# A graph network on one core: where GpSimd waits for its own gathers in a lap of the ring

### What does this kernel compute?

```python
def _gcn_conv(x, W, b, src, dst, norm, n_nodes):
    h = x @ W
    msg = h[src] * norm[:, None]
    out = jax.ops.segment_sum(msg, dst, num_segments=n_nodes)
    return out + b
...
att = jnp.einsum('ehd,ehd->eh', q[dst], k[src]) / scale
...
alpha = ex / (s[dst] + 1e-16)
msg = (v[src] * alpha[:, :, None]).reshape(-1, D)
aggr = jax.ops.segment_sum(msg, dst, num_segments=n)
```

### Which lines change?

Of the three waits for a landing in a lap, those ahead of the second and the sixth group go. The one ahead of the fourth group moves into that group, ahead of its third gather; it still waits for the third gather of the third group.

```diff
-                    if q % 2 == 1:
-                        pool.wait_ge(landed[q * GC - 2], lap * 16 + 16)
-                        pool.sem_inc(slots_seen, 1)
                     pool.wait_ge(groups_freed, lap * RG + q + 1)
                     pool.sem_inc(slots_seen, 1)
                     for j in range(q * GC, (q + 1) * GC):
+                        if q == RG // 2 and j == q * GC + 2:
+                            pool.wait_ge(landed[q * GC - 2], lap * 16 + 16)
+                            pool.sem_inc(slots_seen, 1)
                         pool.indirect_dma_start(
```

### What did one profiled run look like?

One profiled execution on the slowest core, in us unless ns is written; L12 is line 12 of the kernel. 1 busy time (PEld: TensorE's weight loads), 2 busy tenths in 40 slices (PEclk: granted clock), 3 DMA queues, 4 the chain that ended last, 5 costly groups with the idle time before them and its releaser, 6 DMA issues.

```text
span 7331.1 us, 114366 instructions
## 1 busy us (share of the span) xinstructions
PE 4966.1 (68%) x25539; PEld 3793.7 (52%) x25540; DVE 3877.0 (53%) x10619; ACT 674.5 (9%) x1598; POOL 3379.2 (46%) x3512
## 2 busy tenths in 40 slices
PE   2677656667788778886566556677777556676666
PEld 1121445546666656765454444555565445555555
DVE  8644355662344334443344455666666455666665
ACT  0011000000000000000000000011112100011111
POOL 0000365645555455554655565554443465554442
PEclk9955777769888889997777688888888788887887
DMA  1011322314333333333232343333332344333331
GB/s 45 24 53 64 130 74 84 91 57 138 117 120 121 108 112 114 117 91 115 82 92 84 88 120 113 108 107 99 92 94 74 90 118 116 108 104 97 93 91 53
DMA packets 308014, 695.45 MB, mean 95 GB/s; under 512 B 68843, under 2 KB 118116, under 8 KB 306526
## 3 DMA queue, kind: packets, MB, share of 16 engines
q0 software_dynamic: 146944, 381.90, 18.7%
q10 hardware_dynamic: 94612, 196.31, 7.9%
q1 hardware_dynamic: 66250, 114.82, 5.4%
HBM read 624.93 MB, written 67.83 MB: 94 GB/s over the span
## 4 chain that ended last, share of the span: by engine, by line
PE 32%; DVE 23%; another core or an unknown queue 16%; issue 15%; DVEq 9%; ACT 2%; DMA 1%; ACTq 1%; POOL 1%; SPq 0%; POOLq 0%
PE acc_ps L1902 9%; PE acc_ps L1819 4%; PE bank L1882 4%; PE q_ps L1809 3%; DVE dots L1007 2%; DVE wide L1004 2%; DVE masks L822 2%; DVE even_rows L596 2%; PE bank L1944 2%; PE bank L1867 2%; DVE masks L802 1%; DVE msg L1019 1%; PE q_ps L1790 1%; DVEq L724 1%
## 5 line engine op out<-in xcount | busy, mean ns | idle before, releaser
L1405 POOL DMA_INDIRECT ring<-rows,idx_stage x3360 | 3340.6, 994 | 2573.6 <-issue 1110.9
L1902 PE MATMUL acc_ps<-ring,masks 128*128 x4800 | 1080.4, 375 | 409.4 <-DVE masks L802 322.1
L802 DVE SCALAR_TENSOR_TENSOR masks<-dst_f,neg_first,lane 128x256 f32<-128x256 f32 x1200 | 547.7, 484 | 1366.9 <-PE acc_ps L1902 656.2
L1902 PEld LDWEIGHTS acc_ps<-ring,masks 128*128 128x128 f32 x4800 | 870.2, 224 | 565.6 <-issue 492.2
L1819 PE MATMUL acc_ps<-msg,masks 128*128 x3904 | 693.1, 331 | 692.1 <-DVE msg L1019 579.4
L1819 PEld LDWEIGHTS acc_ps<-msg,masks 128*128 128x128 f32 x3904 | 612.6, 229 | 839.2 <-issue 831.1
L1809 PE MATMUL q_ps<-odd_rows,conv_only 128*128 (+1 forms) x3904 | 694.6, 341 | 369.7 <-DVE conv_only L810 321.4
L1809 PEld LDWEIGHTS q_ps<-odd_rows,conv_only 128*128 128x128 f32 x3904 | 636.3, 250 | 415.4 <-issue 411.7
L1390 POOL COPY idx_stage<-src_idx 128x28 int32 (+1 forms) x126 | 32.4, 257 | 1276.2 <-DVE turn_b L743 810.6
L822 DVE SCALAR_TENSOR_TENSOR masks<-dst_f,neg_first,lane 128x512 f32<-128x512 f32 x488 | 366.6, 751 | 267.3 <-remote 190.5
L810 DVE TENSOR_SCALAR conv_only<-conv_only,node_id 128x512 f32 x488 | 244.8, 502 | 457.0 <-remote 177.5
(11 more groups left out here) (304 smaller groups left out, 6239.2 us busy)
## 6 DMA issues: line engine op xcount, KB each, us to landing
conv_only<-dst_rows SPq DMA_DIRECT2D x394, 256.0 KB
ring<-rows,idx_stage POOLq DMA_INDIRECT x3360
adjacency<-odd_rows ACTq DMA_DIRECT2D x10, 3136.0 KB, 8.9
conv_only<-adjacency ACTq DMA_DIRECT2D x70, 384.0 KB
msg<-adjacency ACTq DMA_DIRECT2D x60, 384.0 KB
wide<-adjacency ACTq DMA_DIRECT2D x60, 384.0 KB
turn_b<-adjacency ACTq DMA_DIRECT2D x60, 384.0 KB
part<-adjacency ACTq DMA_DIRECT2D x30, 448.0 KB
```

Of the source, the lines that this page charges most:

```text
L802: return vec.scalar_tensor_tensor(out=to, in0=dst_f[:, bass.ds(col + 2 * h, 2)].unsqueeze(2).broadcast_to([P, 2, P]), scalar=neg_first[:, ...
L1405: pool.indirect_dma_start(ring[:, j, 0:WIDTH[p]], None, tables[p][:, :], bass.IndirectOffsetOnAxis(ap=idx_stage[:, half, j:j + 1], axis=0) ...
L1902: ins = pe.matmul(to, masks[:, u, j, :], rhs, start=False, stop=final and j == GC - 1)
```

### What were the times without the change?

| what | before |
|---|---|
| time, median of 3 | 7344.52 us |
| time of the profiled execution | 7334.12 us |
| its span | 7331.1 us |
| PE busy | 4966.1 us (68%) |
| DVE busy | 3877.0 us (53%) |
| POOL busy | 3379.2 us (46%) |
| L1405, 3360 gathers on POOL: busy, mean of one, idle before them | 3340.6 us, 994 ns, 2573.6 us |
| gathers' queue: bytes, share of 16 DMA engines | 381.90 MB, 18.7% |
| chain that ended last: PE / DVE / another core or an unknown queue / issue | 32% / 23% / 16% / 15% |

### What happened to the run time?

New time over old: 1.0327, so slower.

The change costs time. Ten runs took 7587.31 us (7573.57 to 7604.95) against 7345.72 us before (ten runs, 7321.03 to 7375.84): ratio 1.0327, 95% interval 1.0308 to 1.0346, some 240 us. The profiled execution's span is 7591.3 us, against 7331.1.

What follows compares the result with a forecast made beforehand. The prediction took the convolutions to alternate between a full ring, where POOL waits for slots, and a dry one, where consumers wait for rows. It took 80 us from 7344.5, giving 7265 us, range 7180 to 7345.

Steps and rivals of the forecast that it cites:

- What POOL is freed of: POOL's landing waits: some 394 us paid for 360 waits; two of three go, the third mostly; about 350 us leave.
- Most of it turns into waits for slots: Attention layers and wherever the ring is full: most of the 350 us freed becomes longer waits for a slot.
- the ring: Slots that POOL's gathers fill: when full POOL waits, 657.6 us on ScalarE and 409.7 us on VectorE's larger line.
- 80 us come back in bursts that end with starved consumers: Convolutions: half the freed time, 175 us, put there; a little under half, 80 us, in bursts ending with consumers starved.
- the 12.35 us piece of the chain: Convolutions, ring run dry: piece taken for masks and matmuls waiting for rows that have not landed, 12.35 us.
- The way to the other side: Shared DMA engines: unpaced gathers lengthen landings, a microsecond more on each of some 80 starved bursts, 7420 us; slower 0.12.

Runs made afterwards that it cites:

- the kernel of the stream alone: Separate kernel computing nothing of the reference: 672 gathers in runs of 112, beside independent engine loops; matmuls a microsecond 9.0 without gathers, 0.74 unbroken, 8.3 with a pause every four.

### Why was the prediction wrong?

It said 7265 us (7180 to 7345) and faster; measured were 7587.31 us against 7345.72, ratio 1.0327 (1.0308 to 1.0346).

- **What POOL is freed of.** Said: 350 us of idle time leave POOL. Measured: 323 us (its waits for landings 179.4 to 5.9 us, the idle called issue 1110.9 to 961.2 us). Right.
- **Most of it turns into waits for slots.** Said: the attention layers gain nothing, and so does any place where the ring is full. The waits grew by more than was freed, 591 us with the staging. The direction was right; that the freeing itself would get slower was not seen.
- **The step that failed: 80 us come back in bursts that end with starved consumers, such as the one before the 12.35 us piece of the chain.** It took POOL's idle time for a mere cost, and pieces with no named releaser for late rows. The runs showed the opposite. POOL's pause is what lets the other engines run: while it issues a gather every 1.25 us without a break, each of them comes down to an instruction every 1.4 us. In a kernel with nothing but the gathers and independent loops TensorE fell from 9.0 matmuls a microsecond to 0.36 (one every 2.8 us), and kept 8.3 with a pause of POOL every four gathers. In the 12.35 us piece the matmuls that read the rows are recorded as run by 2407.09, and VectorE, which waited for their signals, went on only at 2412.90, 2.6 us after the end of a stream of twelve gathers. With pauses ahead of all seven groups the pieces without a named releaser fell from 16% of the chain to 2%.
- **The way to the other side.** Said: unpaced gathers pile up behind the adjacency loads, landings take longer, 7420 us. The side was right, the mechanism was not: from issue to landing a gather takes 2.70 us on average before and 2.68 after. What got slower are the engines that use the rows and free the slots.

The main cause of the measured 240 us: the change let the streams grow, from 230 to 725 gathers in ninth place or later of an unbroken stream (no more than 0.9 us of POOL idle between any two), and from 16 to 36 in the longest. In them TensorE issues slowly in the convolutions (gaps ahead of an instruction without a wait grew from 104 to 230 us) and SyncE in the attention layers (instructions of 0.6 to 0.8 us grew from 243 to 387). With three pauses of 1.0 us of memsets in the places of the old waits, and no wait for a landing, the time was that of before (7338.16 us, ratio 0.9992, 0.9971 to 1.0012); with the same memsets in one place it was as slow as the change (ratio 1.0352, 1.0301 to 1.0403).

The fetching of instructions does not explain it. The Trainium skill, "Runtime: NRT & Kernel Launch", section "Instruction fetch mechanics", says that a taken branch out of the fetched window stops the engine until a transfer brings the code. In the trace of after only 8 of the 126 gaps that make up TensorE's 230 us overlap a packet of the instruction queues, and the traces of before and after have about as many of these packets (208 and 207). What the engines share with POOL's gathers, so that they are held up, no run here shows; it stays open.

### What carries over to other kernels?

A wait that looks like pure cost on an engine that generates gathers can be what the others run on: break a stream of indirect DMAs every four gathers or so, by a microsecond in which POOL issues none, and measure that before taking a pacing wait away. In the profile look for "issue" ahead of matmuls that wait for nothing, and for pieces without a named releaser, and lay them beside POOL's timeline. Here three pauses a lap gave the time of before, and seven gave a ratio of 0.9525.

### What did the runs show of the hardware?

- In the kernel of the stream alone, TensorE ran on without a gap to the end of the fifth gather, 6.1 us into the unbroken run; from the sixth on it started a matmul every 0.7 to 2.8 us, and soon one every 2.8 us. SyncE and ScalarE were held up sooner: from the second gather to the fifth each started some 4 instructions a microsecond, against 12 before. In the kernel after, TensorE needed 5 us to come back from a stream of 28, and here it took 17.6 us after the last of the 112:

```profile
278.49 0.37 PE L102 MATMUL bank<-right,left 128*128 128x128 f32 x1 [2.43 <-issue]
280.60 0.37 PE L102 MATMUL bank<-right,left 128*128 128x128 f32 x1 [1.73 <-issue]
282.00 8.21 PE L102 MATMUL bank<-right,left 128*128 128x128 f32 x58 [1.03 <-issue]
```

- TensorE's granted clock was 0.54 over the unbroken stretches, close to the lower of its two levels (1.2 GHz), where its matmuls had become rare, and 1.00 (2.4 GHz) with a pause every four. It is no cause here: gaps of 2.4 us stand between matmuls of 0.37 us.
- In the second round of that kernel, after ScalarE's loop and all but the first 13 us of SyncE's loads had run out, TensorE made 1627 matmuls in 181.4 us with a pause every four, against 1496 in 181.1 us with the other two at work. With a pause every eight it made 609 in 163.6 us, ScalarE's loop having ended 18 us into the stretch, against 390 in 163.7 us in the first round. In that stretch SyncE loaded 50 rows of 256 KB, and the DMA engines moved 123 GB/s instead of 45. What is held up looks shared between the engines, but no run shows it apart from the rest.
